# A two-layer transformer kernel: the passage from the first attention into the FFN without a meeting of the engines, and the FFN's middle in other steps

**Profile.** The page is one execution under the profiler, slowest core; times in us unless marked ns, Lnnn a source line. Parts: engine busy times, 40 slices in busy tenths (PEclk is TensorE's granted clock), DMA queues, the critical chain, the costliest instruction groups (busy, mean ns, idle before and its releaser), DMA issues.

```text
span 2006.1 us, 76634 instructions
## 1 busy us (share of the span) xinstructions
PE 1765.7 (88%) x34914; PEld 1304.1 (65%) x34928; DVE 1153.0 (57%) x2282; ACT 707.3 (35%) x1073; POOL 784.9 (39%) x759
## 2 busy tenths in 40 slices
PE   6899999999999997999898888988888797977993
PEld 4667777777777666565525766766666675766883
DVE  4656657575878765684275555656454554543324
ACT  2343343443334333433303342323333232333431
POOL 2464646565555552253502141323323232014442
PEclk9999999999999999999998998989898998989997
DMA  9500000000000002000210322313131313024666
GB/s 313 175 2 2 2 2 2 2 2 2 2 2 2 2 2 87 21 1 8 54 21 18 76 63 45 74 37 82 34 78 34 80 35 76 19 63 149 204 200 188
DMA packets 81043, 113.48 MB, mean 57 GB/s; under 512 B 9485, under 2 KB 63505, under 8 KB 80288
## 3 DMA queue, kind: packets, MB, share of 16 engines
q1 hardware_dynamic: 71376, 97.16, 17.5%
q0 software_dynamic: 4544, 8.54, 1.2%
q10 hardware_dynamic: 4800, 2.89, 0.5%
HBM read 83.25 MB, written 45.68 MB: 64 GB/s over the span
## 4 chain that ended last, share of the span: by engine, by line
PE 63%; DVE 17%; issue 8%; ACT 5%; POOL 4%; DMA 2%; another core or an unknown queue 1%; SPq 0%; POOLq 0%; ACTq 0%; DVEq 0%
PE psum L1150 60%; DVE colmax L1897 3%; ACT prob L1626 2%; DVE colmax L2055 2%; DVE raw L1885 2%; DVE ctx_sum L1909 2%; DMA arena<-in_pack 1%; DVE rowmax L2063 1%; DVE rowmax L1904 1%; PE psum L1506 1%; ACT arena L1643 1%; PE psum L1217 1%; PE psum L1225 1%; DVE prob L1949 1%
## 5 line engine op out<-in xcount | busy, mean ns | idle before, releaser
L1150 PE MATMUL psum<-arena 128*32 128x32 f32 (+8 forms) x10552 | 598.5, 251 | 76.9 <-issue 50.7
L1150 PEld LDWEIGHTS psum<-arena 128*32 128x32 f32 (+4 forms) x10552 | 465.0, 126 | 177.4 <-issue 105.2
L1643 ACT ACTIVATE arena<-psum 128x1024 f32<-128x1024 f32 (+1 forms) x192 | 169.6, 883 | 360.9 <-PE psum L1150 279.1
L2055 DVE TENSOR_REDUCE colmax<-psum 128x256 bf16<-128x768 f32 (+2 forms) x160 | 178.4, 1115 | 88.5 <-PE psum L1150 59.5
L1150 PE MATMUL psum<-neg_ident,rowmax 128*32 128x128 bf16 (+3 forms) x4352 | 213.6, 252 | 9.8 <-issue 8.5
L1897 DVE TENSOR_REDUCE colmax<-psum 128x512 bf16<-128x2048 f32 (+2 forms) x96 | 168.4, 1754 | 79.2 <-PE psum L1150 79.2
L1150 PE MATMUL psum<-prob,ffw 128*32 128x128 f32 x5120 | 201.5, 275 | 11.0 <-DVE rowmax L1904 9.6
L2063 DVE TENSOR_REDUCE rowmax<-psum 128x2 bf16<-128x256 f32 (+1 forms) x192 | 98.1, 511 | 178.5 <-PE psum L1150 178.3
L1658 ACT COPY ctx_sum<-psum 128x384 f32<-128x384 f32 x128 | 61.4, 480 | 378.4 <-PE psum L1150 334.0
L2292 POOL TENSOR_TENSOR arena<-ctx_sum 128x256 f32<-128x256 f32 x128 | 94.8, 741 | 228.4 <-DVE ctx_sum L1909 216.8
L1150 PEld LDWEIGHTS psum<-neg_ident,rowmax 128*32 128x32 bf16 (+1 forms) x4352 | 138.8, 99 | 48.9 <-issue 37.6
(11 more groups left out here) (266 smaller groups left out, 2558.4 us busy)
## 6 DMA issues: line engine op xcount, KB each, us to landing
arena<-in_pack SPq DMA_DIRECT2D x39, 578.0 KB
sent<-in_empty SPq DMA_DIRECT2D x9, 2112.0 KB, 34.1
arena<-qk_parts SPq DMA_DIRECT2D x96, 128.0 KB
q_copies<-arena SPq DMA_DIRECT2D x32, 256.0 KB, 3.9
prob<-q_copies SPq DMA_DIRECT2D x128, 64.0 KB, 3.0
qk_parts<-arena SPq DMA_DIRECT2D x16, 384.0 KB, 3.0
arena<-sent SPq DMA_DIRECT2D x39, 132.0 KB
ffw<-in_L_w SPq DMA_DIRECT2D x1, 2048.0 KB, 9.2
```

The lines of the kernel that those rows point to most:

```text
L1150: return pe.matmul(o, lhsT, rhs, start=start, stop=stop, skip_group_check=True)
L1643: act.activation(probs_of(i)[:, :, h0 * P:(h0 + nh) * P], slot(n)[:, 0:(i + 1) * W].rearrange("p (j c) -> p j c", c=W), ACT.Exp, scale=HD1 ...
L2055: dve.tensor_reduce(colmax[:, n % 2, 0:W], slot(n)[:, 0:(i + 1) * W].rearrange("p (j c) -> p c j", c=W), AX.X, ALU.max).then_inc(colmax1_d ...
```

**Old kernel.**

| what | value |
|---|---|
| median of 3 runs | 2013.14 us (2011.6 to 2014.02) |
| the profiled execution's own time | 2008.15 us |
| its span in the trace | 2006.1 us |
| TensorE matmul busy | 1765.7 us (88%) |
| TensorE weight load busy | 1304.1 us (65%) |
| VectorE busy | 1153.0 us (57%) |
| ScalarE busy | 707.3 us (35%) |
| GpSimd busy | 784.9 us (39%) |
| mean granted TensorE clock | 0.959 |
| chain that ended last, largest share | PE 63% of the span |

**Computes.**

```python
h = _layernorm(x, axis=-1) * (1 + ca) + sa
x = x + ga * _L0_attn_ref(h, ...)        # 16 query heads, 4 key heads, D = 64, causal, rotated q and k
h = _layernorm(x, axis=-1) * (1 + cb) + sb
x = x + gb * _L0_ffn_ref(h, ...)
...                                      # layer 1: attention with relative positions, then a routed FFN

def _L0_ffn_ref(x, gate_w, w1, w2):      # 8 experts; k = 2 * 512 / 8 = 128 tokens for each expert and batch
    scores = jnp.einsum('ntd,ed->nte', x, gate_w)
    probs = jax.nn.softmax(scores, axis=-1)
    g, m = jax.lax.top_k(probs.transpose(0, 2, 1), k)
    xin = x[batch_idx, m]
    h = jnp.einsum('nekd,edf->nekf', xin, w1)
    h = jax.nn.gelu(h, approximate=False)
    h = jnp.einsum('nekf,efd->nekd', h, w2)
    out_tok = g[..., None] * h
    return jnp.zeros((n, t, d), dtype=x.dtype).at[batch_idx, m].add(out_tok)
```

**Patch.** The two barriers are gone, and waits on single semaphores stand in their place. The loads for the FFN leave the barrier for a step of their own (`ffn_loads`) in the last batch's eighth unit, the FFN's weights waiting until the last unit's products are done. The old step `before_gather` is split into `token_parts` (ScalarE, GpSimd) and `onehots` (VectorE, in blocks of a quarter batch), and `gather` into `gather` and `gates`. The splitting of the probabilities, the token parts of batches 0 and 1 and their one-hots, the first two output projections and gather 0 stand among the last batch's units 8 to 15; the rest of the last batch's end is interleaved with gathers 1 to 3. The token parts get a third buffer. In the middle of the FFN, token parts and one-hots of the second half are made among the first half's experts, the first slots of both halves ahead of the last `down0`, and layer 1's first rotation, copies and splits and the turning of the band become steps among the second half's experts.

```diff
+++ after.py
                  for at in (0, back_at)]
         prob_rest = rope_a[:, 0, 0:NT * B * E].rearrange("p (n b e) -> p n b e", n=NT, b=B)
         parts = [a[:, :, :].rearrange("p a s -> p (a s)").bitcast(BF16)[:, 0:3 * S].rearrange("p (c s) -> p c s", c=3)
-                 for a in (rope_b, raw)]
+                 for a in (rope_b, raw, hT)]
...
+        def parts_of(b):
+            return parts[b % 2 if b < HALF else (b - HALF) % 3]
...
+        copies_of, parted, band_of = {}, {}, {}
+        def finish_rotations(staged=False):
             while turned["pending"]:
                 p = turned["pending"].pop(0)
                 L, what, b, i, z = (p[k] for k in ("L", "what", "b", "i", "z"))
-                n_pool = (4 if what == "key" else 5 + QC) if L else 1
+                n_pool = (0 if what == "key" else 1) if L else 1
                 s = add("rotated", pool=n_pool, L=L, what=what, b=b, i=i, z=z, of=p, prev=turned["last"][z])
                 rotated[L, what, b, i] = turned["last"][z] = s
+                if L and not staged:
+                    if what == "query":
+                        copies(b)
+                    qk_parts(what, b)
+        def copies(b):
+            copies_of[b] = add("copies", pool=QC, b=b)
+        def qk_parts(what, b):
+            parted[what, b] = turned["last"][0] = add("qk_parts", pool=4, what=what, b=b)
...
-        def barrier():
-            add("barrier")
+        def split_prob(half):
+            split_at[half] = add("split_prob", pool=2, half=half)
+        def token_parts(b):
+            parts_at[b] = add("token_parts", pool=2, b=b)
+        def onehots(b, blocks=range(NT)):
+            add("onehots", b=b, blocks=blocks)
+        def before_gather(b):
+            token_parts(b)
+            onehots(b)
+        def gather(b):
+            add("gather", b=b)
+        def gates(b):
+            add("gates", b=b)
...
+        out0, out1, out2, out3, tok, stat_f, center_f, norm_f, router = finish0(B - 1)
+        n = (B - 1) * NU
+        for k, f in ((8, lambda: add("ffn_loads")), (10, lambda: split_prob(0)), (11, lambda: token_parts(0)),
+                     (13, lambda: token_parts(1)), (14, out0), (15, out1), (15, lambda: gather(0))):
+            (side if f in (out0, out1) else late_side).setdefault(n + k, []).append(f)
+        for k, where, b, blocks in ((9, behind, 0, (0, 1)), (10, between, 0, (2,)), (11, behind, 0, (3,)),
+                                    (13, behind, 1, (0,)), (14, behind, 1, (1,)), (15, behind, 1, (2, 3))):
+            where.setdefault(n + k, []).append(lambda b=b, blocks=blocks: onehots(b, blocks))
+        def end():
+            out2()
+            gather(1)
+            token_parts(2)
         order0 = [(q, i, k0) for q in range(2 * KP) for i, k0 in ((3, 0), (1, 4), (2, 0), (0, 4))]
-        attention(order0, first, side, between, behind, late_side, barrier)
-        def split_prob(half):
-            split_at[half] = add("split_prob", pool=2, half=half)
-        def before_gather(b):
-            parts_at[b] = add("before_gather", pool=2, b=b)
-        last_steps = finish0(B - 1)
-        for n, f in enumerate(last_steps[0:6]):
+        attention(order0, first, side, between, behind, late_side, end)
+        for f in (lambda: gates(0), out3, lambda: onehots(2), tok, lambda: token_parts(3), lambda: gates(1),
+                  lambda: onehots(3), lambda: gather(2), stat_f, lambda: gates(2), center_f, lambda: gather(3), norm_f,
+                  lambda: gates(3), router):
             f()
-            if n == 0:
-                split_prob(0)
-            if n == 1:
-                before_gather(0)
-        for b in range(HALF):
-            if b + 1 < HALF:
-                before_gather(b + 1)
-            add("gather", b=b)
-            for f in last_steps[6 + b:7 + b]:
-                f()
         choose = select(1)
         choose.pop(0)()
...
             if r + 1 < E:
                 add("up0", r=r + 1)
+            else:
+                for k in range(BACKS - 1):
+                    add("slots", r=k)
             add("down0", r=r)
             if r:
                 split_y(r - 1)
             for f in choose[0:5]:
                 f()
             choose = choose[5:]
+            if r in (2, 3, 4):
+                token_parts(HALF + r - 2)
             if r == E - 3:
                 slots_transposed()
                 split_prob(1)
-                before_gather(HALF)
+                onehots(HALF)
+            if r == E - 2:
+                onehots(HALF + 1)
         split_y(E - 1)
 
 
-        for r in range(BACKS - 1):
-            add("slots", r=r)
         back_to(0, E)
         q_zero = add("q_zero", pool=1)
         tokens_a, stat_a, center_a, norm_a, key_a, query_a = prepare1(0)
-        for b in range(HALF, B):
-            if b + 1 < B:
-                before_gather(b + 1)
-            add("gather", b=b)
-            if b == HALF:
-                tokens_a()
-                stat_a()
-            if b == HALF + 1:
-                center_a()
+        gather(HALF)
+        gates(HALF)
+        tokens_a()
+        stat_a()
+        onehots(HALF + 2)
+        gather(HALF + 1)
+        gates(HALF + 1)
+        center_a()
+        before_gather(HALF + 3)
         add("first_place")
-        ahead = {E: (norm_a, key_a), E + 2: (query_a,)}
+        for b in range(HALF + 2, B):
+            gather(b)
+            gates(b)
+        def begin(f):
+            f()
+            finish_rotations(True)
+        def turn_band(k):
+            band_of[k] = add("band", aux=1, k=k)
+        ahead = {E: [norm_a, lambda: begin(key_a)], E + 1: [lambda: qk_parts("key", 0)],
+                 E + 2: [lambda: begin(query_a)], E + 3: [lambda: copies(0)],
+                 E + 4: [lambda: qk_parts("query", 0), lambda: turn_band(0)], E + 5: [lambda: turn_band(1)],
+                 E + 6: [lambda: turn_band(2)]}
         add("up0", r=E)
         for r in range(E, 2 * E):
             if r + 1 < 2 * E:
                 add("up0", r=r + 1)
+            else:
+                for k in range(BACKS // 2):
+                    add("slots", r=E + k)
             add("down0", r=r)
             if r > E:
                 split_y(r - 1)
             for f in ahead.get(r, ()):
                 f()
-                finish_rotations()
         split_y(2 * E - 1)
         keys_out(0)
         queries_out(0)
         add("late_tables")
         for r in range(len(PARTS_K)):
             stack("key", 0, r)
-        add("band")
-        for r in range(E, E + BACKS - 1):
-            add("slots", r=r)
+        add("slots", r=E + BACKS // 2)
         for b in range(1, B):
             back_to(b, B * E)
         for r in range(len(PARTS_Q)):
             stack("query", 0, r)
-        barrier()
-        add("v_constants", pool=1)
+        add("v_constants", pool=2)
...
+            scores(0)
             for f in side.get(-1, []):
                 f()
-            scores(0)
...
+        at(5, lambda: add("rank_tables"))
...
-        def meet_all(eng, s):
-            eng.drain().then_inc(meet, 1)
-            eng.wait_ge(meet, 5 * (s.n + 1))
...
+                    if s.kind == "ffn_loads":
+                        w.wait_ge(aux_drained, drained(sel_at[0]))
+                        sp.dma_start(iota, t["iota"]).then_inc(d_iota, 16)
+                        sp.dma_start(iota_col, t["iota_col"]).then_inc(d_iota, 16)
+                        for dst, src in ((wq1, "w_qT"), (wk1, "w_kT"), (wv1, "w_vT"), (wo1, "w_oT"),
+                                         (folds[:, :], "folds"), (rope1, "rope1"), (band, "band")):
+                            sp.dma_start(dst, t[src]).then_inc(d_w1, 16)
+                        sp.dma_start(rel0_row, t["rel_emb"][0:1, :].partition_broadcast(P)).then_inc(d_w1, 16)
+                        w.wait_ge(ctx_full, UNITS)
+                        sp.dma_start(w1, t["L0_w1"].rearrange("e d f -> d e f")).then_inc(d_ff0, 16)
+                        sp.dma_start(w2, t["L0_w2"].rearrange("e (c p) d -> p e c d", p=P)).then_inc(d_ff0, 16)
...
                         w.wait_ge(prob1_ready, n - 1)
+                        w.wait_ge(back_ready, B * E)
...
+                        else:
+                            w.wait_ge(prob_ready, UNITS - 1)
                         for q in range(2):
                             kb = 2 * z + q
                             w.wait_ge(xin_done, 2 * (b - 2) + q + 1)
                             for n in range(NT):
                                 for c in range(3):
-                                    ins = mm(psum[:, kb, :], parts[z][:, c, n * P:(n + 1) * P],
+                                    ins = mm(psum[:, kb, :], parts_of(b)[:, c, n * P:(n + 1) * P],
                                              onehot[:, z, n, 4 * q:4 * q + 4, :], start=(n + c == 0))
                             ins.then_inc(gathered, 1)
+                    elif k == "gates":
+                        b = s["b"]
```

(136 more changed lines are left out.)

41 lines of the change are left out of this document (11 added, 30 removed).

**Estimate beforehand.** TensorE was taken to bound the kernel, with only its short gaps and the clock lost around them to win: 14 + 3.5 + 3 - 2 = 18.5 us, giving 1994.5 us, range 1980 to 2008.

**Outcome.** The kernel now needs 0.73% more time.

The changed kernel took 2025.6 us (median of 10 runs), the kernel before 2012.0 us beside it (10 runs): a ratio of 1.0073, with a 95% interval of 1.0053 to 1.0093. It is slower by 13.6 us, where 18.5 us less had been forecast. The profiled execution took 2030.73 us.

The account below looks back on a forecast made before the run.

Parts of the forecast that it names:

- The preparation moves to where it isn't waited for, so three quarters of the gaps at the passage and in the middle go.: Passage into the FFN and FFN's middle: three quarters of TensorE's 18.7 us of idle gaps won, 14 us.
- Half of the clock lost there comes back.: Passage and FFN's middle: half of the 7.0 us lost to a lower granted clock won back, 3.5 us.
- 2 us for one-hots that delay the column maxima.: Last batch's attention units: 11.2 us of one-hots for two batches move in and delay some column maxima, charged 2 us.
- In the FFN's middle the gaps shrink.: FFN's middle: three stretches with 9.0 us idle and 5.2 us of lost clock, counted in the three-quarters and half shares.
- 3 us at the start of layer 1's attention.: Start of layer 1's attention: a quarter of 11.6 us (4.2 idle, 7.4 clock) won, 3 us; maxima still waited for.
- The way named in which the kernel could be slower: One-hots hold up maxima nearly 11.2 us, gaps move behind the gathers, clock falls again: about 2020 us; chance of slower 0.07.

**Why the prediction was wrong.**

In this part the passage is the stretch of TensorE's work from the last batch of layer 0's attention to the FFN's first `up0`, and the start of layer 1 that of its first masked scores.

The main cause: the change put preparing steps into the lists of ScalarE, GpSimd and VectorE at places where they had to wait themselves or ran long, ahead of steps that TensorE was waiting for. Each of these engines takes its steps in order, so the wait passed on to TensorE, and behind the waits its clock fell. With the order of the steps there put back alone, the passage shrank from 119.9 to 101.9 us and the kernel took 0.9941 times the time of before (0.9918 to 0.9964) in place of 1.0073; with one batch's one-hots moved behind the first half's way back alone, the FFN's first half shrank from 109.3 to 96.5 us and the kernel took 1.0020 (1.0001 to 1.0039).

That engines keep their order is seen in the timelines: a product of 0.72 us on GpSimd ran only behind two differences, the first of which had waited 13.21 us for a cast of ScalarE, and TensorE stood 4.70 us ahead of the last output projections. The Trainium skill, page "PSUM — Partial Sum Buffer", section "Engine vs sequencer instructions", says "ScalarE/VectorE/GpSimdE queues are strict FIFO", and the trace agrees.

- **The preparation moves to where it isn't waited for, so three quarters of the gaps at the passage and in the middle go.** This step failed. Only the length of the moved steps was weighed, not what they themselves wait for, nor what stands behind them on their engine. In the passage TensorE's idle time rose from 15.4 to 26.1 us, and over the passage and both halves of the FFN from 30.0 to 39.7, where 14 us less had been forecast. Three places were shown by moving the steps. ScalarE stood 2.3 and 2.5 us between the two casts of a split, waiting for GpSimd's difference, ahead of an exponential: with the casts a unit apart the passage fell from 119.9 to 110.6 us. GpSimd was given batch 2's token parts ahead of the last unit's product, and their cast stood on ScalarE behind its part of gather 1: with them behind that product, 114.7 us. VectorE was given two batches' one-hots (5.8 and 7.9 us) ahead of the slots: with the second behind the way back, the first half fell to 96.5 us, 1.1 us under the 97.6 of the kernel before, so even there little of the forecast gain came. With all three moved the kernel took 0.9944 (0.9924 to 0.9965).
- **Half of the clock lost there comes back.** The direction was wrong where the waits grew. The sizes were too large as well: the loss was taken over whole stretches, though a lower clock costs nothing in their idle time, which the sum already held as gaps. Over the busy time alone it is 1.4 us at the passage, 4.4 in the middle and 5.8 at the start of layer 1, in place of 1.8, 5.2 and 7.4, which takes 1.0 us off the forecast gain. The passage's mean granted clock fell from 0.98 to 0.90, and its matmuls were busy 93.8 us in place of 86.0. After a wait of 6.86 us three matmuls took 1.46 us where they had taken 0.82 before, that is 1.78 times as long, at a granted clock of 0.50, the lower of the two levels (1.2 and 2.4 GHz). With that wait taken away the idle time fell by 6.2 us and the matmuls right behind it took 4.9 us less; with the passage's old order around it, the same move gave 1.5 us there. The Trainium skill, page "TensorE: Matmul & The Clock Gate", section "What's actually happening", says that a gate lets a share of the clock's pulses through by how busy the array has lately been; by that rule a new wait costs more than its own length, and the traces agree, with 1.5 to 5.1 us more behind one and the same wait of 6.9 us.
- **2 us for one-hots that delay the column maxima.** This wasn't the cost. TensorE's waits for the maxima in the last units were 0.52 and 0.61 us before and after alike, and the passage got 9.3 us shorter with every one-hot left in its place. One-hots did hold TensorE up outside the attention units: 4.18 us ahead of gather 2.
- **In the FFN's middle the gaps shrink.** Half right. The first half lost 11.7 us, the second half gained 12.4 us, from 132.9 to 120.6 us, and took 120.6 us in every kernel with the new steps there. Its idle time fell from 8.6 to 2.1 us, and its clock rose from 0.96 to 1.00. The traces show why, though no run took single steps back: before, GpSimd rotated, copied and split layer 1's queries in one go, ScalarE's cast waited 11.44 us for it, and the next `up0` stood 3.17 us and ran 5.18 us in place of 3.60; the turning of the band began after another 1.27 us of waiting. In the kernel before:

```profile
972.18 0.62 ACT L1707 CAST arena<-ctx_sum 128x512 bf16<-128x512 f32 x1 [11.44 <-POOL ctx_sum L2323]
973.35 5.18 PE L1150 MATMUL psum<-arena,ffw 128*128 128x512 f32 x8 [3.17 <-ACT arena L1698]
...
993.95 1.31 PE L1469 MATMUL psum<-ident,arena 128*128 128x128 f32 x10 [1.27 <-DVE arena L2016]
```

- **3 us at the start of layer 1's attention.** Right in kind, somewhat small: 29.7 to 25.2 us, 4.5 us, 3.2 of them busy time at a clock of 0.93 in place of 0.71.
- **The way named in which the kernel could be slower** had the one-hots hold up the maxima, at about 2020 us. The time came out near it, for another reason: the maxima were not held up. Of waits moved behind the gathers, TensorE had 0.3 and 1.7 us around the router.

The first barrier was worth nothing that could be measured: TensorE waited 1.05 us at it, but without it, with the passage's old order and the FFN's loads issued earlier, that stage took 101.9 us against 101.4. At the second TensorE waited 0.89 us, which is part of the second half's gain; no run put it back alone.

Open is how much of the middle's gain each of its steps brought, and whether the new passage can be made better than the old one: with three waits mended it was still 104.7 us against 102.0, and no run worked on its longest wait, 6.39 us ahead of gather 2.

**What to carry to other kernels.**

Before a step is moved into another stage's list, follow it on each engine that has a part in it: what does that part wait for at its new place, and what stands behind it that the bounding engine needs? A step in which two engines hand work back and forth (cast, difference, cast) holds its queue for the whole exchange and not for its busy time, so it belongs at a place with nothing urgent behind it, or is cut where it waits. And price a new wait of TensorE together with the clock behind it: here that added 1.5 to 5.1 us to a wait of 6.9 us.

**What the runs showed of the hardware that was not expected.**

The granted clock can fall behind short waits: after one of 2.67 us (0.61 us of idle time lay 0.4 us ahead of it) eight matmuls took 2.08 us at a granted clock of 0.50, where eight of the same form took 1.14 us at the upper level. And the same wait did not cost the same. One of 6.85 or 6.86 us stands ahead of the way back in four of the traces, and the matmuls of the way back took 8.3, 9.9, 11.8 and 11.9 us behind it, against 6.8 us in the three traces without it. One of 1.59 us stands ahead of the first half's last gather in all seven traces with the new middle; the gather took 6.81 us in three of them and 5.13 us in four. So the length of a stage's waits does not give its time, and one trace's time behind a wait is good to a few us only.
